# Probabilities as the stationary operand in windowed attention, and all row maxima subtracted by TensorE

## The diff under test

The turned probabilities become the stationary operand (128 keys x 32 queries) and the values with their ones the moving one (36 columns). The sums land with queries on partitions and heads along the free dimension, four query blocks of a tile in four column groups, in the bank from which VectorE divides. `o_copy`, `weighedT` and their buffer are gone. All 20 quads take the shift by TensorE, and `exp_blocks` is gone. The programs of the engines are in another order, and some of the fill products (`keep_warm`) are at other places.

```diff
-            def exp_blocks(g, i):
-                act.wait_ge(max_done, QUADS * g + i + 1)
-                act.wait_ge(turned, QUADS * (g - 1) + i + 1)
-                blocks, cs = layout(g)
-                for m in range(len(blocks)):
-                    part = slice(m * cs, (m + 1) * cs)
-                    ins = activation(prob[:, i, part], SCORE_BANK[i][:, part], ACT.Exp, bias=nmax_offset[:, g, i, m:m + 1])
-                ins.then_inc(exp_done, 1)
...
-            def o_copy(t):
-                act.wait_ge(pv_done, COMPLETE[t])
...
-            def weigh(u):
...
-                    for b in range(2):
-                        dst = OUT_BANK[2 * BQ * b:2 * BQ * b + VC, to:to + BQ * (high - low)]
-                        ins = mm(dst, v_heads[:, j, 2 * a + b, :], turned_blocks(2 * a + b, col, high - low), start=(j == first),
-                                 stop=True, skip_group_check=True)
-                ins.then_inc(pv_done, 1)
-
-            def weighedT(t):
-                pe.wait_ge(o_out, t + 1)
...
+            def weigh(t, i):
+
+                pe.wait_ge(turned, QUADS * LAST_GROUP[t] + i + 1)
...
+                blocks = range(TJ * t, TJ * (t + 1))
+                for r in range(TJ + 1):
+                    for j in blocks:
+                        key = j - TJ + r
+                        if key >= 0:
+                            part = slice(BQ * (j % TJ), BQ * (j % TJ + 1))
+                            at = j * WIN + r * BQ
+                            ins = mm(CHAIN_BANK[t][part, VC * i:VC * (i + 1)], prob_T[:, i, at:at + BQ], v_heads[:, key, i, :],
+                                     start=(key == max(j - TJ, 0)), stop=(r == TJ), skip_group_check=True)
+                ins.then_inc(weighed, 1)
...
             def normalise(t):
-                dve.wait_ge(oT_mm, t + 1)
+                dve.wait_ge(weighed, QUADS * (t + 1))
```

The program of TensorE around the last two groups shows the kind of the new order:

```diff
+            project_out(1)
             score(4)
-            weighedT(1)
-            weigh(6)
-            attn_T(1)
+            weigh(2, 0)
+            weigh(2, 1)
             normed2T(0)
-            weigh(7)
+            shift(4, 0)
+            weigh(2, 2)
+            weigh(2, 3)
+            hidden(0)
             shift(4, 1)
-            project_out(1)
-            hidden(0)
+            shift(4, 2)
+            hidden_gate(0)
             shift(4, 3)
-            hidden_gate(0)
-            weigh(8)
-            weighedT(2)
-            weigh(9)
             attn_T(2)
-            weighedT(3)
+            weigh(3, 0)
             normed2T(1)
+            weigh(3, 1)
             project_out(2)
+            weigh(3, 2)
+            weigh(3, 3)
```

More of the change, by code:

```diff
@@ L43 @@
 NG = len(GROUPS)
-SLOT = (0, 4, 0, 4, 0)
-PIECES = (((0, 4, 0),), ((4, 3, 0), (0, 1, 3)), ((1, 2, 0), (4, 2, 2)), ((6, 1, 0), (0, 3, 1)))
-COMPLETE = (2, 6, 8, 10)
+LAST_GROUP = tuple(max(g for g, blocks in enumerate(GROUPS) if blocks[0] < TJ * (t + 1)) for t in range(TILES))
 POOL_NORMS, POOL_GATES, POOL_POWERS = 2, 2, 2
 NORM1_POOL = 2
-OFFSET = ((2, 0), (2, 2), (3, 0), (3, 2), (4, 0), (4, 2))
-def handed_back(g, i):
-    return QUADS * g + i + 1 - sum(o <= (g, i) for o in OFFSET)
 PACK = 5 * P + 12 + 2 * BQ
@@ L122, in build @@
         v_heads = sb("v_heads", [P, NJ, QUADS, VC])
-        nmax_offset = sb("nmax_offset", [P, NG, QUADS, 4])
         nmax = sb("nmax", [P, NG, QUADS, 4], FP32R)
@@ L127, in build @@
         prob_T = sb("prob_T", [P, QUADS, (NJ + 1) * WIN])
-        o_sb = sb("o_sb", [P, TILES, 2, P])
         rden = sb("rden", [P, TILES, HEADS])
@@ L155, in build @@
         V_BANK = (X, Y)
-        CHAIN_BANK = (Y, TURN_BANK, S0, S2)
+        CHAIN_BANK = (OUT_BANK, TURN_BANK, Y, S0)
         GATE_BANK = (X, X, S1, S3)
@@ L187, in build @@
             sem(n) for n in ("heads_dve", "heads_act", "heads_pool", "v_mm", "v_out", "vbd_ready"))
-        scores, max_done, shifted, exp_done, turned, pv_done, o_out, oT_mm, den_done, attn_done = (
-            sem(n) for n in ("scores", "max_done", "shifted", "exp_done", "turned", "pv_done", "o_out", "oT_mm",
-                             "den_done", "attn_done"))
+        scores, max_done, shifted, exp_done, turned, weighed, den_done, attn_done = (
+            sem(n) for n in ("scores", "max_done", "shifted", "exp_done", "turned", "weighed", "den_done", "attn_done"))
         (attnT_mm, attnT_out, wo_mm, h_ready, hxy_ready, h_stats, h_mv, ln_h, h_rstd, n2_pool, n2_dve, n2T_mm, n2T_out,
@@ L217, in layout @@
             return GROUPS[g], (P if g == 0 else WIN)
-        def turned_blocks(i, start, n):
-            return prob_T[:, i, start:start + n * P].rearrange("p (j c) -> p j c", c=P)[:, :, 0:BQ]
         def corners(bank, n):
@@ L320, in _ @@
             power(2)
-            ones_columns()
+            rope_both()
             norm1(2)
-            rope_both()
             rope_one(0)
@@ L327, in _ @@
             residual_input(1)
+            ones_columns()
             residual_input(2)
@@ L333, in _ @@
             gate(0)
-            gate(1)
             residual_sum(1)
             residual_sum(2)
+            gate(1)
             power_2(0)
@@ L418, in exp @@
             def exp(g, i):
-                act.wait_ge(shifted, handed_back(g, i))
+                act.wait_ge(shifted, QUADS * g + i + 1)
                 if g > 0:
@@ L516, in _ @@
             yn_ln(0)
+            x_ln(2)
             yn_exp(0)
             mag_ln(1)
+            mag_exp(1)
             square(2)
-            mag_exp(1)
             normedT(0)
+            yn_ln(1)
+            x_exp(2)
+            yn_exp(1)
             mag_ln(2)
-            yn_ln(1)
-            x_ln(2)
-            yn_exp(1)
+            y_ln(0)
             mag_exp(2)
-            x_exp(2)
+            normedT(1)
             split_heads(0, 0)
@@ L530, in _ @@
             split_heads(0, 2)
-            y_ln(0)
+            yn_ln(2)
             y_ln(1)
-            normedT(1)
-            yn_ln(2)
             yn_exp(2)
+            y_exp(0)
+            split_heads(1, 0)
+            split_heads(1, 1)
+            spread_values(0, 0)
             exp(0, 0)
-            y_ln(2)
+            split_heads(1, 2)
             exp(0, 1)
-            spread_values(0, 0)
             normedT(2)
@@ L542, in _ @@
             exp(0, 3)
-            split_heads(1, 0)
-            split_heads(1, 1)
-            split_heads(1, 2)
             split_heads(1, 3)
             spread_values(0, 1)
+            y_ln(2)
+            y_exp(1)
             spread_values(0, 2)
@@ L552, in _ @@
             split_heads(2, 2)
-            y_exp(0)
-            y_exp(1)
             exp(1, 0)
-            split_heads(2, 3)
             exp(1, 1)
@@ L559, in _ @@
             exp(1, 3)
-            spread_values(1, 0)
+            split_heads(2, 3)
+            exp(2, 0)
+            exp(2, 1)
+            exp(2, 2)
+            exp(2, 3)
+            attn_T(0)
+            spread_values(1, 0)
+            y_exp(2)
+            exp(3, 0)
+            exp(3, 1)
+            exp(3, 2)
+            exp(3, 3)
+            attn_T(1)
             spread_values(1, 1)
             spread_values(1, 2)
[L563 to L575, removed]
             h_ln(0)
             h_exp(0)
-            attn_T(1)
-            exp_blocks(4, 0)
+            spread_values(1, 3)
             normed2T(0)
+            h_ln(1)
+            exp(4, 0)
             exp(4, 1)
-            o_copy(2)
-            exp_blocks(4, 2)
+            h_exp(1)
+            exp(4, 2)
             exp(4, 3)
             sigmoid_exp(0)
-            h_ln(1)
-            h_exp(1)
-            o_copy(3)
+            attn_T(2)
             sigmoid_ln(0)
-            attn_T(2)
+            sigmoid_out(0)
             normed2T(1)
-            sigmoid_out(0)
+            h_ln(2)
             attn_T(3)
-            h_ln(2)
             h_exp(2)
             sigmoid_exp(1)
+            sigmoid_ln(1)
             normed2T(2)
@@ L599, in _ @@
             h_exp(3)
-            sigmoid_ln(1)
             sigmoid_out(1)
@@ L603, in _ @@
             sigmoid_exp(2)
+            sigmoid_ln(2)
             turned_x2(0)
-            sigmoid_ln(2)
             sigmoid_out(2)
@@ L608, in _ @@
             sigmoid_ln(3)
+            square_2(0)
             sigmoid_out(3)
             turned_x2(1)
+            mag2_ln(0)
             x2_ln(0)
-            square_2(0)
             x2_ln(1)
+            square_2(1)
             x2_exp(0)
+            mag2_exp(0)
+            x2_ln(2)
             x2_exp(1)
[L616 to L619, removed]
             turned_x2(2)
@@ L622, in _ @@
             turned_x2(3)
+            x2_exp(2)
             x2_ln(3)
-            x2_exp(2)
             square_2(2)
@@ L697, in rotate @@
                 dve.wait_ge(proj_mm[i], k + 1)
-                if k == 0 and i == 0:
+                if k == 0:
                     dve.wait_ge(tables_in, 16)
@@ L722, in maximum @@
                 n = len(blocks)
```

(148 more changed lines are left out.)

## The program it belongs to

```python
def spectral(x):                       # weights cos(theta+noise), sin(phi+noise)
    real, imag = x @ cos_w, x @ sin_w
    return sqrt(real * real + imag * imag)

def attn_layer(x):
    n = layernorm(x, g1, b1)
    q, k, v = rope(n @ wq), rope(n @ wk), n @ wv      # 16 heads of 8
    mask = (j <= i) & (i - j <= 128)                  # a causal window
    probs = softmax(where(mask, q @ k.T * scale, min))
    h = x + (probs @ v) @ wo
    m = layernorm(h, g2, b2)
    return h + (silu(m @ w1) * (m @ w3)) @ w2         # hidden width 352

x = x + 0.5 * spectral(norm(x))
x = x + attn_layer(norm(x))
x = x + 0.5 * spectral(norm(x))
```

## Where the time went without the edit

| what | before |
|---|---|
| median of three runs | 66.82 us |
| the profiled execution: its time | 66.77 us |
| its span on the slowest core | 65.0 us (64.7 to 65.0 over the cores) |
| TensorE busy | 56.8 us, 727 products |
| VectorE busy | 48.9 us |
| ScalarE busy | 48.1 us |
| maximum of a quad (L723) | 20 of about 0.65 us |
| turn of a quad (L733) | 20 of 0.66 us |
| shift of a quad (L1008) | 14 of 0.46 us |
| exponential of a quad (L344) | 14 of 0.58 us |
| exponential of one block with a bias (L344) | 18 of 0.40 us, 5.8 us in all |
| products with the values (L1031) | 256, 9.9 us in all |

### Its profile

One profiled execution on the slowest core, in us unless ns is written; L12 is line 12 of the kernel. 1 busy time (PEld: TensorE's weight loads), 2 busy tenths in 40 slices (PEclk: granted clock), 3 DMA queues, 4 the chain that ended last, 5 costly groups with the idle time before them and its releaser, 6 DMA issues.

```text
span 65.0 us, 1883 instructions; the slowest of 8 cores (64.7 to 65.0 us)
## 1 busy us (share of the span) xinstructions
PE 56.8 (87%) x727; PEld 41.5 (64%) x727; DVE 48.9 (75%) x132; ACT 48.1 (74%) x148; POOL 17.7 (27%) x38
## 2 busy tenths in 40 slices
PE   0899999897999999999989999999988999998400
PEld 0325655455776677578858748899967898975100
DVE  1239075499899989959998995999947888897440
ACT  2514998888399999996924963499288699999940
POOL 5600052610580357204000004000087209134000
PEclk9999999999999999999999999999999999999965
DMA  0558992000000000000000000000000000000121
GB/s 0 179 144 102 410 364 76 0 0 0 5 15 0 0 0 10 0 0 10 0 0 0 10 0 0 0 0 10 0 0 0 0 0 0 0 10 0 40 69 52
DMA packets 1720, 2.45 MB, mean 38 GB/s; under 512 B 176, under 2 KB 1200, under 8 KB 1712
## 3 DMA queue, kind: packets, MB, share of 16 engines
q1 hardware_dynamic: 1568, 2.07, 10.8%
q10 hardware_dynamic: 144, 0.26, 1.2%
HBM read 2.07 MB, written 0.26 MB: 36 GB/s over the span
## 4 chain that ended last, share of the span: by engine, by line
PE 54%; ACT 29%; DVE 7%; issue 4%; POOL 1%; POOLq 0%; DVEq 0%; ACTq 0%
PE ps L1031 9%; PE ps L997 8%; PE ps L894 8%; ACT sig L344 6%; ACT prob L344 6%; PE ps L1008 5%; ACT mag L344 5%; PE ps L944 5%; PE ps L899 3%; PE ps L1049 3%; ACT ln_var L344 2%; ACT rstd L344 2%; ACT sq L344 2%; PE ps L957 2%; PE ps L1069 2%
## 5 line engine op out<-in xcount | busy, mean ns | idle before, releaser
L733 DVE STREAM_TRANSPOSE prob_T<-prob 128x480 f32<-128x480 f32 (+1 forms) x20 | 12.4, 659 | 0.1
L1031 PE MATMUL ps<-prob_T,v_heads 128*36 128x96 f32 (+3 forms) x256 | 9.9, 227 | 0.1
L894 PE MATMUL ps<-ident_b 128*128 128x512 bf16 x21 | 8.3, 484 | 1.9 <-POOL ident_b L252 1.9
L1031 PEld LDWEIGHTS ps<-prob_T,v_heads 128*36 128x36 f32 x256 | 8.9, 113 | 1.7 <-issue 1.3
L723 DVE TENSOR_REDUCE nmax<-ps 128x3 fp32r<-128x480 f32 (+1 forms) x14 | 8.8, 659 | 0.5 <-PE ps L997 0.5
L344 ACT ACTIVATE prob<-ps 128x480 f32<-128x480 f32 (+1 forms) x14 | 7.8, 584 | 1.6 <-PE ps L1008 1.5
L344 ACT ACTIVATE prob<-ps,nmax_offset 128x160 f32<-128x160 f32 x18 | 5.8, 399 | 2.5 <-DVE nmax_offset L723 2.5
L344 ACT ACTIVATE ln_var<-mv,const_col 128x1 f32<-128x1 f32 (+1 forms) x17 | 4.7, 289 | 2.3 <-DVE mv L648 2.2
L1008 PE MATMUL ps<-nmax,ident_r 128*128 128x480 f32 (+1 forms) x14 | 6.1, 459 | 0.0
L303 POOL TENSOR_SCALAR n<-h,mv,rstd 128x128 f32<-128x128 f32 x2 | 1.6, 792 | 16.6 <-ACT rstd L344 16.6
L997 PE MATMUL ps<-rope,q_heads 32*128 32x160 f32 (+4 forms) x128 | 5.6, 304 | 0.3 <-ACT q_heads L344 0.3
(11 more groups left out here) (102 smaller groups left out, 120.4 us busy)
## 6 DMA issues: line engine op xcount, KB each, us to landing
late_sb<-late SPq DMA_DIRECT2D x1, 640.0 KB, 5.9
cos_sin<-tables SPq DMA_DIRECT2D x1, 512.0 KB, 4.1
qkv_sb<-qkv SPq DMA_DIRECT2D x1, 358.0 KB, 4.2
raw<-angles ACTq DMA_DIRECT2D x1, 256.0 KB, 3.4
out<-x SPq DMA_DIRECT2D x4, 64.0 KB, 1.6
xt<-x SPq DMA_DIRECT2D x2, 64.0 KB, 3.2
xt<-x SPq DMA_DIRECT2D x1, 128.0 KB, 3.2
```

The costliest lines, as they stand in the source:

```text
L733: v.transpose(dst, src).then_inc(turned, 1)
L894: mm(bank.rearrange("p (b n) -> p b n", b=4), ident_b[:, :], ident_b[:].unsqueeze(1).to_broadcast([P, 4, P]), start=True, stop=True)
L1031: ins = mm(dst, v_heads[:, j, 2 * a + b, :], turned_blocks(2 * a + b, col, high - low), start=(j == first), stop=True, skip_group_check=True)
```

## Measured

The edit cost 0.84% of the run time.

The changed kernel takes 67.28 us (median of five runs, 67.19 to 67.75) against 66.82 us (66.73 to 67.0) of the kernel before in the same comparison. The ratio is 1.0084 with an interval of 1.0045 to 1.0123: a loss of 0.8%, small but clear of the noise, where 64.4 us, 3.6% less than before, had been forecast.

A forecast was written before the change was run, and what follows sets the result against it. TensorE sets the pace, but VectorE's 3.0 us of idle time bounds the gain: about two thirds, 2.0 us, plus perhaps 0.4 us from the early groups, gives 64.4 us, range 62.8 to 66.0.

The forecast's parts named there:

- 280 products at 12 ns each, 3.4 us: TensorE's new products with the values: estimated 3.4 us in all, against ten times about 1 us in the old form.
- TensorE 6 us lighter: TensorE overall: shorter products and no turning back of sums (some 2.5 us), less six more shifts (about 2.6 us).
- The row that gave the 12 ns: Profile row of the products making the values, also 32 stationary columns and four column groups: 32 took 0.39 us.
- ScalarE did become lighter as forecast: ScalarE: copies go and 18 exponentials of 0.40 us become six of 0.58 us, some 4 us in all.
- VectorE bounds the gain, with two thirds of its 3.0 us of idle time to be had: Third group's scores to last weighted sums, four stretches: VectorE keeps its maxima and turns; expected gain 2.0 us.
- the end would gain most, 2.1 us in a row against 0.3 us: Ahead of the last division: half a group's products, copy and turning back, 2.1 us, become about 0.3 us of products.
- taking the first products out of the early groups gives 0.4 us: Early groups: taking the first product with the values out of them may give 0.4 us more.
- six exponentials now waiting for a shift are the way to lose: Six quads wait in TensorE's queue, six times about 0.45 us, less 1.7 us at the end: 67.8 us; slower, chance 0.08.

## Afterwards

### Why the prediction was wrong

**The main cause: the products with the values are twice as many records of TensorE as the forecast counted, and at these widths the price goes by the record.** The forecast put 280 products at 12 ns each, 3.4 us, and made TensorE 6 us lighter. This term is the step that failed. The program has 280 products, but each fp32 product is two records in the trace: 560, each about 13 ns in a row (38 took 0.50 us), some 7.4 us, and 8.2 us busy. The row that gave the 12 ns showed 32 records, which were 16 products, and the 28 of the old form in that row were records too; so records were set against products. TensorE as a whole went from 56.8 to 55.2 us. The test is a pair of kernels equal but for the number of records: with the changed kernel's products as 280 bf16 records it took 65.54 us, with the same columns cut into 560 it took 67.15 us. The changed kernel itself, with 560 fp32 records, takes 67.28 us, against 66.82 us before. ScalarE did become lighter as forecast, 48.1 to 44.2 us.

**Why that comes out slower and not equal.** TensorE's ordered queue stays the limit of the third group of scores: the products of the first tile and of half the second, 160 records, stand between that group's scores and the next. The group takes 6.73 to 7.38 us, against 5.41 us before and 5.50 us with 280 records. Without the gaps after TensorE's 340th and 467th record it takes 6.48 or 6.49 us on every core; the rest, 0.25 to 0.90 us, is those two gaps, in which TensorE stops. The gains on either side (0.63 us ahead of the group, 0.66 us in the fourth) pay for that on a typical core, which ends nearly where it did. TensorE stops once more after its 722nd record. All three gaps are different on each core: the core with 1.21 us of them had a span of 65.7 us, the one with 0.31 us a span of 64.6 us. Since the time is the slowest core's, the result is 0.46 us worse.

**What the stops wait for: instructions.** They lie 127 and 255 records apart, and each record has a weight load of its own, so that is about 256 and 512 instructions. The profile counts 8 packets of instructions of 16 KiB, 0.13 MB, where there were 6, 0.10 MB. The Trainium skill, in "Runtime: NRT & Kernel Launch", section "Instruction fetch mechanics", says that instructions are fetched in blocks of 256, 16 KiB each, and that crossing a block is mostly hidden. The distances and the packets of this case agree with the block; "mostly hidden" doesn't hold here, with gaps of up to 0.57 us at one of these counts. The traces tie the stops to the packets. In the changed kernel and the five variants of it that have 560 records for these products, TensorE stopped for over 0.15 us 109 times after record 340, 467, 722 or 850, and each time it went on 1.19 to 1.55 us after the landing of such a packet, while the record ahead of the stop had begun at anything from 0.10 to 1.30 us after it. In the kernel before and in the one with 280 records the last packet had landed 2.2 to 6.0 us before the records after the 340th and the 467th, and no gap there differs between the cores. So the count alone makes no stop; this fits stops where the records ahead have outrun the next packet. It fits, too, that an earlier start of the products won so little: with the copy of the ones put back early the packet ahead of the first stop landed at 28.8 to 29.6 us, as in the changed kernel, and the stop grew. What happens between a landing and TensorE's going on is not recorded.

**That VectorE bounds the gain, with two thirds of its 3.0 us of idle time to be had: the bound held, the two thirds did not come, since TensorE didn't give way.** VectorE's idle time in the same stretches became 3.4 us. With 280 records it is 1.0 us on a core that kept the full clock, and the median core's span is 2.3 us shorter (62.45 against 64.75), about the forecast's 2.4 us. But the time of that kernel is 65.54 us and not 64.4: two of its cores ran 3.4 us at the lower clock level and came in 1.1 and 1.3 us after the median core. For that the forecast had no term.

**That the end would gain most, 2.1 us in a row against 0.3 us: mis-sized.** The last products, again 0.50 us a quad, still take 0.88 us in a row ahead of the last division. From the start of the last maximum to that division it is 5.26 us instead of 6.18, so 0.9 us is won there. But the last maximum itself starts 1.66 us later (44.14 against 42.48 us): 0.68 us because its group starts later, and 0.98 us because the group's four maxima take longer, with a turn and two other steps between them in VectorE's new order.

**That taking the first products out of the early groups gives 0.4 us: near, but not shown.** The third group's first maximum comes at 28.29 us instead of 28.92 us, 0.63 us sooner. No run separates this from the rest of the new order, which also moved other work ahead of that group.

**That six exponentials now waiting for a shift are the way to lose: not it.** The time came out near the 67.8 us that this would have given, but by luck: with these six quads given their maximum as a bias again the changed kernel took 67.25 us, no different. Nor was it GpSimd's late copy of the ones: put back early, it took 67.11 us, 0.2 us less and within the noise. Nor is the new order as such shown to be at fault: the kernel with 280 records has it too and is faster than before. With both parts in the old order the time was 68.45 us, and with the new products alone in it 68.96 us, because there the granted clock of TensorE was at its lower level for 3.4 us on two cores in the first and on all eight in the second.

### What to carry to other kernels

Before pricing a product by a row, count how many records one product of the program makes (fp32 made two here), and price small products by the record, not by their columns. A form that turns few wide products into many narrow ones can leave TensorE as full as it was, and its instructions can run out before the next packet of them is there; work saved ahead of such a stop is then lost in it. Look at every core: when the median core stands still and the slowest moves, look for gaps at the same count of instructions, and for the granted clock, before looking at the schedule.

### What the runs showed of the hardware

- By busy time a record of 36 fp32 columns took 14.6 ns (8.2 us for 560), one of 18 bf16 columns 12.5 ns (7.0 us for 560) and one of 36 bf16 columns 15.4 ns (4.3 us for 280): here the number of records is the price, and the columns matter little.
- An fp32 product with these operands was two records, each with a weight load; the same product in bf16 was one.
- TensorE stopped after fixed counts of records: after 340, 467 and 722 in the changed kernel, with half-width products and with the copy of the ones put back, after 340 and 722 with six maxima as a bias, after 340, 722 and 850 in the two kernels with the old order. At 340, 722 and 850 it stood within products with the values each time, at 467 within scores that follow two quads of them. The gaps were 0.01 to 0.57 us by core in the changed kernel, and 0.80 to 1.24 us after 722 in the run with the new products alone. TensorE went on 1.19 to 1.55 us after a packet of 16 KiB of instructions had landed.
- After 2 us with only six records the granted clock of one core was at its lower level for 3.4 us (0.56 and 0.58 in the next two stretches of 2 us), and that core's span was 66.8 us, while a core with 16 records in that time kept 1.00 and had a span of 64.2 us. It is not the number of records alone: in the run with the new products alone two cores with five records in such a stretch kept 1.00, and one with five and one with six fell to 0.56 and 0.54.
